# A graph network in four passes: the last steps of pass 3 in an earlier order, whole masks and adds, and a last pass that begins with rows already in place

**Profiler page.** The page is one execution under the profiler, slowest core; times in us unless marked ns, Lnnn a source line. Parts: engine busy times, 40 slices in busy tenths (PEclk is TensorE's granted clock), DMA queues, the critical chain, the costliest instruction groups (busy, mean ns, idle before and its releaser), DMA issues. The chain is left out here.

```text
span 1849.7 us, 30895 instructions
## 1 busy us (share of the span) xinstructions
PE 1433.2 (77%) x8976; PEld 1159.2 (63%) x8976; DVE 1163.0 (63%) x5423; ACT 1001.3 (54%) x2550; POOL 1294.5 (70%) x1240
## 2 busy tenths in 40 slices
PE   3676888877748878786776479988998896788985
PEld 1565677755627767565565257777776775677774
DVE  2555777755504333233323289999998895499998
ACT  1555787755502222222222068878887783477776
POOL 5776777777777777777777777777777773344443
PEclk8677998897878878989889699999999997799998
DMA  8999999954349999986665257888788852489996
GB/s 230 257 259 268 280 276 253 254 145 128 86 155 288 287 293 308 321 262 209 191 211 161 63 168 259 272 264 266 263 271 256 253 168 66 176 333 360 364 373 239
DMA packets 377535, 441.09 MB, mean 238 GB/s; under 512 B 258876, under 2 KB 284732, under 8 KB 377304
## 3 DMA queue, kind: packets, MB, share of 16 engines
q1 hardware_dynamic: 326660, 343.08, 60.9%
q0 software_dynamic: 43936, 77.19, 14.5%
q10 hardware_dynamic: 6772, 18.83, 2.9%
HBM read 248.87 MB, written 193.42 MB: 239 GB/s over the span
## 5 line engine op out<-in xcount | busy, mean ns | idle before, releaser
L487 POOL DMA_INDIRECT third<-work,row_i x196 | 196.3, 1001 | 91.6 <-issue 57.6
L482 POOL DMA_INDIRECT work<-first,src_i x196 | 199.7, 1019 | 62.5 <-issue 57.6
L487 POOL DMA_INDIRECT second<-work,half_i x196 | 199.4, 1017 | 59.7 <-issue 58.2
L487 POOL DMA_INDIRECT first<-work,half_i x196 | 195.1, 995 | 65.0 <-issue 58.2
L482 POOL DMA_INDIRECT work<-second,src_i x196 | 192.3, 981 | 62.3 <-issue 58.2
L456 PE MATMUL psum<-ones,ident 128*128 128x512 f32 x350 | 173.3, 644 | 57.0 <-DVE work L1217 25.6
L774 ACT ACTIVATE work<-work,shift,rstd 128x96 f32<-128x96 f32 (+1 forms) x392 | 150.2, 456 | 113.0 <-DVE shift L743 113.0
L1650 POOL TENSOR_TENSOR rstd<-var_eps,minus_half 128x8 f32<-128x8 f32 x49 | 112.0, 2285 | 133.7 <-DVE var_eps L1694 133.7
L475 DVE SCALAR_TENSOR_TENSOR aggs<-follows,aggs,psum 97x128 f32<-97x128 uint8 x585 | 197.4, 337 | 1.7 <-PE psum L845 0.9
L1023 ACT ACTIVATE work<-psum 128x384 f32<-128x384 f32 (+1 forms) x98 | 45.4, 489 | 232.4 <-DMA second<-work 163.2
L482 POOL DMA_INDIRECT same<-in_x,src_i x128 | 128.1, 1001 | 45.9 <-issue 38.1
(11 more groups left out here) (146 smaller groups left out, 3808.0 us busy)
## 6 DMA issues: line engine op xcount, KB each, us to landing
work<-in_x SPq DMA_DIRECT2D x96, 384.0 KB
work<-first SPq DMA_DIRECT2D x48, 768.0 KB
work<-second SPq DMA_DIRECT2D x39, 768.0 KB
first<-fill SPq DMA_DIRECT2D x25, 750.0 KB
second<-fill SPq DMA_DIRECT2D x25, 750.0 KB
third<-zeros SPq DMA_DIRECT2D x25, 750.0 KB
first<-work SPq DMA_DIRECT2D x48, 384.0 KB
second<-work SPq DMA_DIRECT2D x48, 384.0 KB
```

What stands on the lines that cost most here:

```text
L482: pool.indirect_dma_start(to[:, k, :], None, table, at).then_inc(done, 16)
L487: pool.indirect_dma_start(table, at, of[:, k, :], None).then_inc(done, 16)
```

**Starting point.**

| what | before |
|---|---|
| median of three runs | 1856.57 us |
| profiled execution, its span | 1851.35 us, 1849.7 us |
| TensorE busy | 1433.2 us (77%) |
| VectorE busy | 1163.0 us (63%) |
| ScalarE busy | 1001.3 us (54%) |
| GpSimd busy | 1294.5 us (70%) |
| HBM read, written | 248.87 MB, 193.42 MB |

**Task.**

```python
h = relu(layernorm(x))                       # layer 0: two SAGE convolutions, mean over edges
h = relu(mean_aggr(h[src], dst) @ Wl1.T + bl1 + h @ Wr1.T)
x = x + mean_aggr(h[src], dst) @ Wl2.T + bl2 + h @ Wr2.T
h = relu(layernorm(x))                       # layer 1: gated messages along the edges
e = concat([h[src], edge_attr])
m = gelu(e @ mW1 + mb1) @ mW2 + mb2
g = sigmoid(gelu(e @ gW1 + gb1) @ gW2 + gb2)
agg = segment_sum(m * g, dst)
u = gelu(concat([h, agg]) @ uW1 + ub1) @ uW2 + ub2
out = x + layernorm(h + u) * ln_g + ln_b
```

**Modification.**

- The gather at the very start of GpSimd's program, whose data nothing uses, is gone, and with it the waits on it.
- The four `follows` masks of a unit (pass 1) become one instruction; in pass 2 the pairs of adds become one each.
- Pass 3: the order of TensorE's last steps is that of all others again; the bias of the ten kept steps is added one step later.
- The x1 and h2 tiles of steps 36, 37 and 38 and the hidden tiles of 37 and 38 stay in pass 3's buffers and are neither stored nor loaded. Pass 4 takes 37, 38 and 36 as its first steps that are not kept, and its buffers are laid around them.

```diff
-                pool.wait_ge(s_edges, 48)
-                pool.indirect_dma_start(same[:, 0, 0:D], None, x, bass.IndirectOffsetOnAxis(ap=src_i[:, 0:1], axis=0))\
-                    .then_inc(s_primed, 16)
                 done(pool.memset(wl1[:, :], 0.0))
...
                     def mask_follows(u):
-                        for k in range(Q):
-                            here = line[:, u % 3, 1 + k * P:1 + (k + 1) * P]
-                            before = line[:, u % 3, k * P:k * P + 1]
-                            last = nc.vector.tensor_tensor(follows[:, u * Q + k, :], here,
-                                                           before.broadcast_to([P, P]), ALU.is_equal)
-                        last.then_inc(masked, 1)
+                        here = by_tile(line[:, u % 3, 1:1 + Q * P])
+                        before = by_tile(line[:, u % 3, 0:Q * P])[:, :, 0:1]
+                        nc.vector.tensor_tensor(follows[:, u * Q:(u + 1) * Q, :], here,
+                                                before.broadcast_to([P, Q, P]), ALU.is_equal).then_inc(masked, 1)
...
                     def keep(n):
-                        if n < FIRST_KEPT:
+                        if n < FIRST_KEPT - ROWS_STAY:
...
                     def store(n):
-                        if n < FIRST_KEPT:
+                        if n < FIRST_KEPT - HID_STAY:
...
+                    def biased_at(t):
+                        soon, late = number(t, ROWS_BEHIND + 1), number(t, ROWS_BEHIND + 2)
+                        if soon is not None and soon < FIRST_KEPT:
+                            return soon
+                        return late if late is not None and late >= FIRST_KEPT else None
...
-                        ahead = u + 6 >= UNITS
                         if u + 4 >= ROWS_BEHIND:
-                            pe.wait_ge(rows_copied, min(2 * (u + 4 - ROWS_BEHIND) + (0 if ahead else 1), 2 * STEPS))
+                            pe.wait_ge(rows_copied, min(2 * (u + 4 - ROWS_BEHIND) + 1, 2 * STEPS))
...
-                        ahead = n + 2 + ROWS_BEHIND >= UNITS
-                        weighed = min(n + ROWS_BEHIND - 4 + (1 if ahead else h), UNITS)
+                        weighed = min(n + ROWS_BEHIND - 4 + h, UNITS)
...
-                    ticks(UNITS, (6, lambda u: weigh(u) if u + 6 >= UNITS else None),
-                          (2 + behind, lambda n: multiply_rows(n, 0)), (2, hide), (3, message), (1, turn),
-                          (6, lambda u: weigh(u) if u + 6 < UNITS else None), (4, aggregate),
-                          (2 + behind, lambda n: multiply_rows(n, 1)), (1 + behind, turn_rows))
+                    ticks(UNITS, (2 + behind, lambda n: multiply_rows(n, 0)), (2, hide), (3, message), (1, turn),
+                          (6, weigh), (4, aggregate), (2 + behind, lambda n: multiply_rows(n, 1)),
+                          (1 + behind, turn_rows))
...
+            led = [FIRST_KEPT - 2, FIRST_KEPT - 1, first_stay]
+            x1_rows = [staying["rows"][:, n % 3, 0:T * D] for n in led] + [fresh[:, 0, :]]
+            h2_rows = [staying["rows"][:, n % 3, T * D:2 * T * D] for n in led] + [fresh[:, 1, :]]
+            hid_rows = [staying["hid"][:, n % 2, :] for n in led[0:HID_STAY]] + [fresh[:, 2, :]]
...
-            order, stay, load_next = [], FIRST_KEPT, 0
+            order, stay, to_load = [], FIRST_KEPT, led + list(range(first_stay))
```

More of the change, by code:

```diff
@@ L56 @@
 FIRST_KEPT = STEPS - KEPT
+ROWS_STAY = 3
+HID_STAY = 2
 TAIL_SLOTS = 16
@@ L221, in gnn_kernel @@
         s_flag = sem("s_flag")
-        s_primed = sem("s_primed")
         flag_f = sb("flag_f", [P, 1])
@@ L344, in _ @@
                 with pool.If(unsorted > 0):
-                    pool.wait_ge(s_primed, 16)
                     pool.iota(frac_i, [[1, RANK_CHUNK]], base=0, channel_multiplier=0).then_inc(r_iota, 1)
@@ L662, in number_rows @@
                         done(nc.vector.tensor_scalar(half_i[:, :], b[:, :], 2.0, 1.0, ALU.mult, ALU.add))
-                    dve.wait_ge(s_primed, 16)
                     number_rows()
@@ L957, in add @@
                         dve.wait_ge(loaded[s], arrivals(n, 3))
[L958 to L961, removed]
+                        v = in_rows[0:p, s, :].rearrange("p (t d) -> p t d", t=T)[:, h * H:(h + 1) * H, :]
+                        nc.vector.tensor_tensor(v[:, :, 0:D], v[:, :, 0:D], v[:, :, D:2 * D],
+                                                ALU.add).then_inc(added, 1)
                     def add_edges(u):
                         dve.wait_ge(gathered[u % 4], 16 * Q * use(u, 4))
[L965 to L968, removed]
+                        v = by_tile(edge_rows[:, u % 4, :])
+                        nc.vector.tensor_tensor(v[:, :, 0:D], v[:, :, 0:D], v[:, :, D:2 * D],
+                                                ALU.add).then_inc(edge_added, 1)
                     def finish(u):
@@ L1084, in _ @@
                     ticks(STEPS, (1, turn), (2, multiply), (1, aggregate), (3, weigh), (2, keep_warm))
+        staying = {}
         def third_pass():
@@ L1100, in third_pass @@
             out_rows = piece(work, 2, T * D)
+            staying.update(rows=in_rows, spare=row_cols, hid=out_rows)
             gathered = [sem(f"c_gathered{s}") for s in range(4)]
@@ L1190, in _ @@
                     for s in range(3):
-                        sp.wait_ge(kept[s], 2 * arrivals(max(range(s, FIRST_KEPT, 3)), 3))
+                        sp.wait_ge(kept[s], 2 * arrivals(max(range(s, FIRST_KEPT - ROWS_STAY, 3)), 3))
                     for s in range(2):
-                        sp.wait_ge(stored[s], arrivals(max(range(s, FIRST_KEPT, 2)), 2))
+                        sp.wait_ge(stored[s], arrivals(max(range(s, FIRST_KEPT - HID_STAY, 2)), 2))
                 @block.gpsimd
@@ L1363, in number @@
                         return t - lag if 0 <= t - lag < UNITS else None
+                    def biased_at(t):
[3 more added lines that the diff above has]
+                        return late if late is not None and late >= FIRST_KEPT else None
                     for t in range(UNITS + 6):
-                        step(t, number(t, 0), number(t, ROWS_BEHIND), number(t, ROWS_BEHIND + 1), number(t, 4), number(t, 5),
+                        step(t, number(t, 0), number(t, ROWS_BEHIND), biased_at(t), number(t, 4), number(t, 5),
                              number(t, 6))
@@ L1535, in _, with cols_of @@
                     behind = ROWS_BEHIND
-                    ticks(UNITS, (6, lambda u: weigh(u) if u + 6 >= UNITS else None),
-                          (2 + behind, lambda n: multiply_rows(n, 0)), (2, hide), (3, message), (1, turn),
-                          (6, lambda u: weigh(u) if u + 6 < UNITS else None), (4, aggregate),
-                          (2 + behind, lambda n: multiply_rows(n, 1)), (1 + behind, turn_rows))
+                    ticks(UNITS, (2 + behind, lambda n: multiply_rows(n, 0)), (2, hide), (3, message), (1, turn),
+                          (6, weigh), (4, aggregate), (2 + behind, lambda n: multiply_rows(n, 1)),
+                          (1 + behind, turn_rows))
         def fourth_pass():
             taken[0] = 0
-            cols = piece(work, 4, H * P)
-            h2_rows = piece(work, 4, T * D)
-            hid_rows = piece(work, 3, T * D)
+            cols = piece(work, 2, H * P)
+            cols2 = staying["spare"]
             agg_rows = piece(work, 4, T * D)
-            x1_rows = piece(work, 4, T * D)
             result_rows = piece(work, 3, T * D)
+            fresh = piece(work, 3, T * D)
+            assert taken[0] <= 8832
+            first_stay = FIRST_KEPT - ROWS_STAY
+            led = [FIRST_KEPT - 2, FIRST_KEPT - 1, first_stay]
+            x1_rows = [staying["rows"][:, n % 3, 0:T * D] for n in led] + [fresh[:, 0, :]]
+            h2_rows = [staying["rows"][:, n % 3, T * D:2 * T * D] for n in led] + [fresh[:, 1, :]]
+            hid_rows = [staying["hid"][:, n % 2, :] for n in led[0:HID_STAY]] + [fresh[:, 2, :]]
+            def cols_of(v):
+                return (cols if v % 4 < 2 else cols2)[:, v % 2, :]
             free = [of_masks[:, at:at + T * D] for at in range(KEPT_AT + KEPT * 3 * T * D, EP - T * D + 1, T * D)]
@@ L1561, in fourth_pass @@
                 else:
-                    order.append(load_next)
-                    load_next += 1
-            assert stay == STEPS and load_next == FIRST_KEPT
+                    order.append(to_load.pop(0))
+            assert stay == STEPS and not to_load
             places = [j for j in range(STEPS) if order[j] < FIRST_KEPT]
@@ L1569, in number, with landed @@
                 return places.index(j)
-            def landed(steps, i, slots):
-                return 16 * sum(len(pieces(steps[k])) for k in range(i % slots, i + 1, slots))
+            def landed(steps, i, slots, there=0):
+                return 16 * sum(len(pieces(steps[k])) for k in range(i % slots, i + 1, slots) if k >= there)
```

(34 more changed lines are left out.)

**Outcome.** Run time went down by 1.3%.

The changed kernel takes 1829.14 us (median of four runs, 1826.71 to 1832.27) against 1855.7 us before: 26.6 us less, a ratio of 0.9865 with a 95% interval of 0.9836 to 0.9893. The forecast was 1833 us. The two profiled executions differ by 23.0 us (1849.7 and 1826.7 us of span).

A forecast was written before the change was run, and what follows sets the result against it. The prediction saw GpSimd limiting the start and passes 1 and 2, VectorE waiting for ScalarE at pass 3's end, and VectorE busy through pass 4. Gains 3.5 + 16 + 4 = 23.5 us of 1856.6 gave 1833 us, between 1822 and 1845.

The forecast's parts named there:

- The drain of pass 3: 16 us forecast: End of pass 3: late bias and old order take away VectorE's 24.7 us wait for normalized rows; 16 us kept as gain.
- The 16 us kept of the 24.7: End of pass 3: four of five waits precede the last normalization; row products, copies and a later last scatter remain.
- The danger named as the strongest: Pass 3's drain: last weighing waits behind last row product, some 3 us more in six steps, 1868 us; slower 0.03.
- The start: 3.5 us forecast: Start: without the unused gather ScalarE begins soon after 1 us and the first block ends about 3.5 us earlier.
- Passes 1 and 2: nothing forecast: Passes 1 and 2: GpSimd is the limit; whole masks and adds shorten only VectorE, which has time to spare: nothing.
- Pass 4: 4 us forecast: Pass 4, first 100 us: eight fewer stores and loads leave room for output stores, first adds come sooner: 4 us.

**Why the prediction was right, and which of its steps were not.**

**The main cause is the order of TensorE's last six steps in pass 3.** With the weighing of the edge sums put first again, and all else of the change kept, the kernel took 1842.7 us instead of 1829.1, and the drain, the stretch from VectorE's last step with edges to the end of pass 3, took 70.1 us, against 54.6 in the changed kernel and 72.7 before. With only the bias put back to its early place the kernel took 1827.8 us, as fast as the changed one. With the order and the late bias alone, on the kernel before, it took 1832.6 us, 25.5 us less than that kernel's 1858.1 in the same session. As shares of the whole gain these do not add up: the order is worth 13.5 us on top of the rest of the change, and the rest without it 15.4 us, but only 3.4 on top of the order. The seven runs of the kernel before in that session range from 1851 to 1864 us, and which part of its time varies so is open. In the stretch that the order touches the profiles agree better: the order is worth 15.5 us there on top of the rest, and 20.4 with the late bias alone.

**The drain of pass 3: 16 us forecast, 18.1 us in the profiles.** The prediction saw the 24.7 us in which VectorE waited for ScalarE's normalized rows, and that ScalarE was late because TensorE's row product stood behind the weighing of the edge sums and VectorE's copy of them. That was the mechanism. It failed where it let the later bias and the order take the wait away together, and my later theory, that the early bias was the main cause, was wrong too. With the order alone, the early bias waited 0.8 us. With the late bias alone, VectorE waited 14.5 us for the tanh of the gates instead. The wait was one side of a loop: VectorE's copy released TensorE's row product, that released ScalarE's copy, and VectorE needed what stood behind this copy in ScalarE's program. Moving the place where VectorE met ScalarE left the loop nearly as long as it was (70.1 us of drain, 72.7 before); taking the product from behind the copy opened it.

**The 16 us kept of the 24.7 had two reasons, and neither is borne out.** One was that four of the five waits sit before the last normalization: counted to VectorE's last normalization at 1576.6 us they are three, of 17.8 us, and these are what the drain lost. The other was that the last scatter comes later inside its step: it starts 17.3 us after VectorE's last normalization both before and after. Behind that normalization VectorE waited 8.4 us before, for the rows and once for the weighing, and waits 8.4 us for the weighing in the changed kernel. So that 16 lies near 18.1 is in part luck. The danger named as the strongest, some 3 us more in each of the six steps because the last weighing would stand behind the last row product, did not come either; the four steps with rows took 8.5 us each, where before they took 8.7 to 16.0.

**The start: 3.5 us forecast, 0.7 us at the end of pass 1 in the profiles.** The first block did end 4 us sooner (first load of pass 1 at 10.36 us, 14.34 before). The step that failed is that this would stay a gain to the end of pass 1. Taking the unused gather out had a price that was not seen: the first real one started at 16.98 us, 1.9 us later than before. But the price explains little. With the unused gather put back behind the constants the first real one came at 11.04 us, yet the first scatter, which waits for the tables' fills, came only 1.3 us sooner, and the median was 1830.3 us, no gain that can be told from the spread. The first scatter did come 4.2 us sooner in the changed kernel than before (156.7 and 160.9 us); the issues behind it were slower. From there to pass 2 GpSimd was busy for 287.4 us against 283.9, and all else in that stretch is 89.3 us in both. Such a difference need not be the change's: another profile with the start of before shows 286.6 us there, with its first scatter at 157.7. What makes an issue longer is open. Over all profiles pass 2 begins at 533.6 and 534.1 us with the start of before, at 531.1 to 533.4 with the new one, and at 528.8 with the unused gather behind the constants, in the fastest of that kernel's five runs.

**Passes 1 and 2: nothing forecast, 4.0 us less in pass 2 of the profiled pair.** VectorE's instructions did shrink: the four masks of a unit, 279 ns each, became one of 682 ns. The four overlap in the trace and keep VectorE busy for 884 ns of a unit (43.3 us in 49 units, 33.4 after), so that 202 ns per unit are saved, and not the 434 by which the sum of the four is longer than the one. The Trainium skill, "VectorE: DVE Perf Modes", section on the TRN2 errata, says that each such instruction pays a fixed time beside that of its elements; the trace agrees, with 1.05 ns for each of the 384 added elements and 145 ns of an instruction's span that do not depend on them, of which a part overlaps with the next instruction. GpSimd issues all through pass 2, as the prediction had it, and its indirect DMAs take 1.0 us each: pass 2 less GpSimd's busy time is 122.0 us in all six profiles, and the 4.0 us are its issues, 399.2 us before and 395.2 after. The Trainium skill, "Perfetto Trace Analysis", section on DMA instructions of GpSimd, says that such a span ends when the descriptors are made, not when the data has moved; here a gather's data landed 2.8 us after the issue in the first 20 us before the change. Why the issues were shorter, and so whether whole adds shorten the pass, is not settled: two profiles with split adds took 519.2 and 521.2 us, four with whole ones 513.4 to 517.2.

**Pass 4: 4 us forecast, 1.0 us in the profiles.** Over all profiles the pass takes 252.6 and 253.1 us with all the stores and loads of before, and 250.9 to 253.7 without the eight, so that no gain can be told. The step that failed is that fewer stores and loads would give room that VectorE lacked. VectorE itself waits for no output store in the profile; ScalarE does, for 33.9 us over the pass before and 40.8 after. VectorE's idle time of the first 100 us was nearly all the filling of the pipeline, 12.3 us of it in the first 50 us of the pass before and 11.5 after: the third add came 2.9 us sooner after the first load, but VectorE then waited 2.94 us for TensorE's product instead of 0.78, and the first statistics came 0.7 us sooner (10.1 us, 10.8 before). After that VectorE is the limit, with the DMA as busy as before. VectorE's busy time in the second 50 us of the pass (the third sum of each row), before and after:

```profile
1647.00:1697.00 50.00, 43.29 (x290) 36.18 (x288) 48.48 (x180) 37.53 (x106) 23.53 (x11) 0.97 0.98 360
```

```profile
1625.00:1675.00 50.00, 43.60 (x298) 36.23 (x297) 49.28 (x178) 38.55 (x106) 25.12 (x11) 1.00 0.97 369
```

The total came out near the forecast, 1829 against 1833 us, because the drain gave a little more than was claimed and the parts that were claimed and missed were small. In the profiled pair 5.8 of the 7.5 us claimed for the start and for pass 4 did not come, and pass 2, for which nothing was claimed, gave 4.0: that the sum agrees so well is in part luck.

**What to carry to other kernels.**

A wait that one engine ends is to be followed back through the programs of the engines behind it until it meets the engine where it began; if it does, it is a loop, and it has to be opened where an instruction stands behind one that it does not need. Moving the consumer only gives the wait another name. Gains claimed off the limiting engine (stores saved while VectorE is 97% busy, gathers started sooner while the fills gate the scatters) should be set at nothing until a row shows that engine waiting for them.

**What was not expected of the hardware.**

GpSimd's first indirect DMA behind the first barrier started 6.6 us after the other engines had gone on (16.98 us, with SyncE's first load at 10.36; 17.80 and 17.11 us in two other profiles with the same start) when it was the first of the program, and 0.7 us after them when an unused one had run before (11.04 and 10.33 us, or 15.05 and 14.34 us). The copy of the edge attributes was filling the DMA engines meanwhile, but they were as busy when the first gather came at 11.04 us; what exactly GpSimd waited for, the traces do not say. The Trainium skill, "GPSIMD Engine Reference", section on instruction dispatch, states about 6 us for the first call of freshly loaded code on GpSimd, with no instruction in the profile. The size is that of the 5.9 us that the first real gather gained, but the rest of this case's trace does not bear it out: the unused gather, itself the first of the program, started 0.9 us after VectorE had begun on the same loaded indices (5.35 and 4.43 us), with no 6 us ahead of it.
